# Last rows of a routed feed-forward kernel: tiles 13 and 14 of the last product taken through 16-bit parts and a DMA transpose, and the sum of tile 14 moved from GpSimd to VectorE

## The chip, the cores and the metric

One core of one Trainium2 chip runs the whole program. The metric is device time in microseconds (us) of one execution; the kernel before has a median of 179.65 us over three runs (179.34 to 179.88). Engines are named as the profile names them: PE is TensorE (matmul), PEld its weight load, DVE is VectorE, ACT is ScalarE, POOL is GpSimd, SP is SyncE, and a q behind a name is the engine's sequencer.

## What is computed

The input is 2048 tokens of 512 numbers. Each token goes to one of four experts (by its token id), and the result is added to the token; then a second layer with a binarised weight is added:

```python
x = x + _L0_xattn_ref(_layernorm(x), itok, ctx, ctx, ctx)
#   per expert e:  g = silu(h @ W[e].T); u = h @ W[e].T; y = (g * u) @ W[e].T, kept where the token is of expert e
x = x + _L0_ffn_ref(_layernorm(x), weight, bias)
#   h2 @ (where(weight >= 0, 1, -1) * mean(abs(weight), row)).T + bias
```

The layer norm has eps 1e-5. All inputs and the output are 32-bit floats.

## The kernel before

The tokens are sorted by expert and gathered into 16 tiles of 128 rows (`xs`, tiles 0 to 15). Work on experts goes by items (a tile with one expert), 19 of them, 0 to 18; `LAST_ITEM` is 18 and `LAST_TILE` is 15. For an item PE makes `product1` (into `ps_z`), ACT and DVE the gated product `gu` (`gate`), PE transposes it (`transpose_g`) and makes `product2` (into `ps_y`), and DVE adds that to the tile (`residual`). Each of these products is made of a high and a low part of its operands, since one 32-bit pass isn't precise enough: `make_..._hi` on ACT and `rest` on DVE make the two parts.

When all items that touch a tile j are done, its second layer starts: `stats2(j)` on DVE, `constants2(j)` on POOL (the reciprocal root `rs2`), `norm2(j)` on ACT (`h2`), `add_bias(j)` on POOL (into `xs`), then the last product (`product3...`) on PE, the scaling by `alpha2` on DVE into the one buffer `scaled`, the sum with `xs` on POOL into one of two `out_rows`, and an indirect DMA from POOL's queue that scatters the rows (the last two are `finish(j, half)`).

For the last product `h2` must be transposed. There are two ways in the code:

- Tiles 0 to 12 (`BY_DMA` is 13): ACT writes `h2` times `rs2` as a 16-bit high part (`make_part_hi`, L393), DVE the 16-bit remainder (`make_part_lo`, L615), SP issues one DMA transpose of both (L244), and PE multiplies by 16-bit signs (`product3_parts`, L848, 8 matmuls). There are two buffers `parts` and two `partsT`, by the parity of j, so tile 13 uses buffers 1 and tile 14 buffers 0.
- Tiles 13, 14 and 15: PE transposes `h2` (`transpose2`, L758, 4 matmuls of 128 columns), ACT makes the high part and DVE the remainder from PSUM, and PE multiplies by 32-bit signs (`product3`, L829 and L830, 8 matmuls, for tile 15 16 of half the columns).

The order of the work on every engine is the order in which the code is written; engines meet by semaphores that count. A wait stands ahead of its instruction, and everything behind it on that engine waits too. Tile 15 and item 18 end the program: item 18's second product is made in two halves of 256 columns (`ps_warm`, `ps_half`), so that DVE's sums and statistics of tile 15 (L713 to L717) start at the first half, and tile 15's last product is also in two halves (`ps_z`, `ps_gT`), followed on DVE by L729 and L732 for each half. The output rows of tile 15 are scattered from `h`. In this stretch DVE's `scale` (L631) for tiles 13 and 14 writes `scaled`, which it may only do when POOL's sum of the tile before (L315) has read it.

A few lines carry this:

```python
dve.wait_ge(s_m, j + 1)
at_least(dve, s_out, j)
v.scalar_tensor_tensor(scaled[:], ps[:], rs2[:, j:j + 1], alpha2[:], ALU.mult, ALU.mult)
...
g.tensor_tensor(out_rows[half][:], tile_of(xs, j), scaled[:], ALU.add).then_inc(s_out, 1)
```

Of the kernel before, what the change touches and what calls it, by code (L numbers as in the profile page):

```python
# [29 lines left out]
NT = T // P  # L30
# [6 lines left out]
LAST_ITEM, LAST_TILE = NI - 1, NT - 1  # L37
BY_DMA = NT - 3
UNIT = 2048.0


def xattn_ffn(nc, x, token_ids, ctx_t, weight, weight_t, bias, out):
# [5 lines left out]
    with ctx:  # L48
# [3 lines left out]
        def sem(name):  # L52
            return ctx.enter_context(nc.semaphore(name))
# [137 lines left out]
        def tile_of(buf, j):  # L191
            return buf[:, bass.ds(j * D, D)]
# [58 lines left out]
        def _(pool):  # L251
# [56 lines left out]
            def finish(j, half):  # L308

                if j >= 2:  # L310

                    pool.wait_ge(s_scattered[half], (j - half) * 8)
                pool.wait_ge(s_scaled, j + 1)
                pool.wait_ge(s_xb, j + 1)
                g.tensor_tensor(out_rows[half][:], tile_of(xs, j), scaled[:], ALU.add).then_inc(s_out, 1)  # L315
                pool.wait_ge(s_out, j + 1)
                scatter(out_rows[half], token_of[:, j:j + 1], half)

            def scatter(rows, places, half):
                pool.indirect_dma_start(  # L320
                    out=out, out_offset=bass.IndirectOffsetOnAxis(ap=places, axis=0),
                    in_=rows[:], in_offset=None).then_inc(s_scattered[half], 16)

# [25 lines left out]
            finish(LAST_TILE - 2, 1)  # L349
            finish(LAST_TILE - 1, 0)  # L350
            pool.wait_ge(s_out_last, 2)
            scatter(h, token_of[:, LAST_TILE:], 1)


        @block.scalar
        def _(act):
# [37 lines left out]

            def make_h2T_hi(j):
                act.wait_ge(s_h2T_ps, j - BY_DMA + 1)
                at_least(act, s_m, j)
                a.activation(h2T_hi[:], ps_h2T[:], ACT.Copy).then_inc(s_h2T_hi, 1)

            def norm2(j):  # L400
                act.wait_ge(s_stats2, j + 1)
                if j <= BY_DMA:
                    at_least(act, s_part_lo, j)
                else:
                    act.wait_ge(s_h2T_ps, j - BY_DMA)
                a.activation(h2[:], tile_of(xs, j), ACT.Identity, bias=mv2[:, j, 0:1], scale=-1.0).then_inc(s_h2, 1)  # L406
# [48 lines left out]
            for i in range(2, LAST_ITEM):  # L455
                body(i)
            make_silu(LAST_ITEM)
            make_gT_hi(LAST_ITEM, hT_hi)
            norm2(LAST_TILE - 1)
            make_h2T_hi(LAST_TILE - 2)  # L460
            act.wait_ge(s_h2T_ps, LAST_TILE - BY_DMA)
            a.activation(gT_hi[:], ps_h2T[:], ACT.Copy).then_inc(s_h2T_hi, 1)
            norm2(LAST_TILE)
            act.wait_ge(s_h2T_ps, NT - BY_DMA)
            act.wait_ge(s_m, LAST_TILE - 1)
            a.activation(h2T_hi[:], ps_hT[:], ACT.Copy).then_inc(s_h2T_hi, 1)
# [3 lines left out]
        def _(dve):  # L470
# [154 lines left out]

            def scale(j, ps=ps_m):

                dve.wait_ge(s_m, j + 1)
                at_least(dve, s_out, j)
                dve.wait_ge(s_rs2, j + 1)  # L630
                v.scalar_tensor_tensor(scaled[:], ps[:], rs2[:, j:j + 1], alpha2[:], ALU.mult, ALU.mult)\  # L631
                 .then_inc(s_scaled, 1)

            def gate(i):
# [64 lines left out]
            for i in range(2, LAST_ITEM):  # L699
                body(i)  # L700
            tile_17, tile_18 = (load(dve, item_tile, j, NT - 1) for j in (LAST_ITEM - 1, LAST_ITEM))
            gate(LAST_ITEM)
            residual(LAST_ITEM - 1, tile_17)
            stats2(LAST_TILE - 1)
            rest(hT_lo, ps_gT, hT_hi, s_gT_hi, s_gT_lo, LAST_ITEM)
            scale_normed(LAST_TILE - 3)
            rest(h2T_lo, ps_h2T, h2T_hi, s_h2T_hi, s_h2T_lo, 0)
            for n, (ps, cols) in enumerate(zip(y_halves, COL_HALVES)):
# [8 lines left out]
            v.bn_aggr(mv2[:, LAST_TILE], bn2[:, LAST_TILE:]).then_inc(s_stats2, 1)  # L717
            rest(gT_lo, ps_h2T, gT_hi, s_h2T_hi, s_h2T_lo, 1)
            add_bias(LAST_TILE)
            scale(LAST_TILE - 2)  # L720
            rest(h2T_lo, ps_hT, h2T_hi, s_h2T_hi, s_h2T_lo, 2)


            scale(LAST_TILE - 1, ps_y)
            dve.wait_ge(s_rs2, NT)
# [11 lines left out]
        def _(pe):  # L737
# [28 lines left out]
            def transpose2(j):
                pe.wait_ge(s_h2, j + 1)
                at_least(pe, s_h2T_lo, j - BY_DMA)
                transpose(ps_h2T, lambda b: h2[:, b * P:(b + 1) * P]).then_inc(s_h2T_ps, 1)

# [61 lines left out]

            def start_product3(j):
                if j == BY_DMA:
                    pe.wait_ge(s_sign, KD)
                pe.wait_ge(s_h2T_lo, j - BY_DMA + 1)
                pe.wait_ge(s_scaled, j)

            def product3_parts(j):

                if j == 0:
                    pe.wait_ge(s_sign16, KD)
                pe.wait_ge(s_partsT[j % 2], 16 * (j // 2 + 1))
                at_least(pe, s_scaled, j)
                for part in range(2):
                    for k in range(KD):
                        block = partsT[j % 2][:, part * D + k * P:part * D + (k + 1) * P]
                        last = t.matmul(ps_m[:], block, half_sign16[:, k], start=(part == 0 and k == 0),  # L848
                                        stop=(part == 1 and k == KD - 1))
                last.then_inc(s_m, 1)  # L850
# [44 lines left out]
            for n, (ps, cols) in enumerate(zip(y_halves, COL_HALVES)):  # L895
# [35 lines left out]
```

## Time and profile before

| | us |
|---|---|
| median of three runs (lowest, highest) | 179.65 (179.34, 179.88) |
| the profiled execution's own time | 179.77 |
| its span in the profile | 177.6 |
| PE busy | 163.9 |
| DVE busy | 126.9 |
| POOL busy | 109.8 |
| ACT busy | 80.7 |

The span is the part of the profiled execution that the profile covers, from its first instruction to its last; the 2.17 us between it and the execution's own time lie around it. Busy times are of the span. Start times below are us from the span's start. In a row of the timeline an instruction has its start, its duration, its engine, its line, what it writes and reads, and in brackets how long its engine sat idle before it and what ended that.

### The profile page before, as it was taken

To read this page: it belongs to the slowest core of one execution; us is meant where nothing else is said; L and a number is where in the kernel's file an instruction comes from. 1 tells how busy PE (TensorE), PEld (TensorE's weight loads), DVE (VectorE), ACT (ScalarE), POOL (GpSimd) and SP (SyncE) were. 2 spreads that over 40 slices of the span, in tenths; PEclk is the share of its full clock that TensorE was granted. 3 is DMA by queue.
4 is the path that set the end of the run, shared out by engine and by line. 5 is a ranking of instruction groups with operands and counts; after the bars stand their busy time and mean duration, and the time that the engine had idled before them with its cause. 6 is when DMAs were issued, how large, how long until landed. Compare 5 with 4: busy or idle time off the path is not lost.

```text
span 177.6 us, 3109 instructions
## 1 busy us (share of the span) xinstructions
PE 163.9 (92%) x815; PEld 122.3 (69%) x815; DVE 126.9 (71%) x253; ACT 80.7 (45%) x135; POOL 109.8 (62%) x168
## 2 busy tenths in 40 slices
PE   4998998799999899999999999999999999999940
PEld 1436786588886687777768687877778787878730
DVE  3989887785877749696967777575767757528880
ACT  5363667845475343444471725345272715223400
POOL 4176587883073666666695767777676754637682
PEclk9999999999999999999999999999999999999996
DMA  4949999642004313131313242131313132300113
GB/s 91 381 127 294 377 376 390 216 129 54 0 2 118 61 63 59 59 59 63 59 59 59 81 99 57 65 59 63 59 59 59 63 84 58 95 4 2 59 59 118
DMA packets 20431, 18.82 MB, mean 106 GB/s; under 512 B 15040, under 2 KB 15040, under 8 KB 20416
## 3 DMA queue, kind: packets, MB, share of 16 engines
q1 hardware_dynamic: 17856, 10.24, 21.1%
q0 software_dynamic: 2560, 8.39, 13.6%
q8 instruction: 8, 0.13, 0.3%
q14 instruction: 7, 0.06, 0.2%
HBM read 11.02 MB, written 4.20 MB: 86 GB/s over the span
## 4 chain that ended last, share of the span: by engine, by line
PE 69%; DMA 11%; DVE 6%; ACT 4%; issue 3%; POOL 2%; DVEq 1%; POOLq 1%; ACTq 0%; SPq 0%
PE ps_z L777 15%; PE ps_y L777 14%; PE ps_m L848 13%; PE ps_z L784 7%; PE ps_y L784 7%; DMA alpha_dram<-row_abs 5%; PE ps_gT L758 4%; PE ps_hT L758 4%; DMA raw<-raw 3%; DMA xs<-in_x,token_of 2%; POOL out_rows L315 1%; ACT h L369 1%; DVE bn L587 1%; PE ps_m L777 1%; DMA tid<-in_token_ids 1%
## 5 line engine op out<-in xcount | busy, mean ns | idle before, releaser
L385 ACT ACTIVATE gT_hi<-ps_gT 128x512 fp32r<-128x512 f32 x18 | 10.8, 598 | 43.9 <-PE ps_gT L758 43.9
L315 POOL TENSOR_TENSOR out_rows<-xs,scaled 128x512 f32<-128x512 f32 x15 | 19.6, 1307 | 15.5 <-issue 13.0
L283 POOL TENSOR_SCALAR var<-mv 128x1 f32<-128x1 f32 x35 | 10.7, 307 | 29.0 <-DVE mv L608 25.2
L848 PE MATMUL ps_m<-raw 128*128 128x512 f16 x104 | 24.6, 379 | 0.5 <-DMA raw<-raw 0.5
L615 DVE SCALAR_TENSOR_TENSOR raw<-h,rs,raw 128x512 f16<-128x512 f32 x13 | 11.9, 915 | 16.4 <-ACT raw L393 16.4
L275 POOL DMA_INDIRECT xs<-in_x,token_of x16 | 17.3, 1082 | 9.3 <-DVE token_of L540 5.3
L777 PE MATMUL ps_z<-ct_hi,hT_hi 128*128 x72 | 21.2, 416 | 1.9 <-issue 1.6
L601 DVE TENSOR_TENSOR xs<-ps_y,xs 128x512 f32 x18 | 12.4, 692 | 14.6 <-PE ps_y L784 13.3
L286 POOL TENSOR_TENSOR rs<-var,minus_half 128x1 f32<-128x1 f32 x35 | 20.6, 589 | 2.9
L777 PE MATMUL ps_y<-ct_hi,gT_hi 128*128 x72 | 22.2, 429 | 0.3 <-DVE xs L601 0.3
L784 PE MATMUL ps_y<-ct_hi,gT_lo 128*128 x72 | 19.6, 394 | 0.0
L784 PE MATMUL ps_z<-ct_hi,hT_lo 128*128 x72 | 19.6, 394 | 0.0
L777 PE MATMUL ps_y<-ct_lo,gT_hi 128*128 x72 | 19.4, 391 | 0.0
L777 PE MATMUL ps_z<-ct_lo,hT_hi 128*128 x72 | 19.4, 391 | 0.0
L306 POOL TENSOR_TENSOR xs<-xs,bias_bc 128x512 f32<-128x512 f32 x15 | 19.1, 1272 | 0.0
L406 ACT ACTIVATE h<-xs,mv 128x512 f32<-128x512 f32 x16 | 11.6, 724 | 16.5 <-DVE mv L608 16.2
L320 POOL DMA_INDIRECT out_rows_dram<-out_rows,token_of x15 | 15.5, 1036 | 4.3 <-POOL out_rows L315 4.3
L638 DVE SCALAR_TENSOR_TENSOR gu<-ps_z,rs_in,silu 128x512 f32<-128x512 f32 x18 | 13.3, 741 | 5.4 <-ACT silu L377 4.2
L848 PEld LDWEIGHTS ps_m<-raw 128*128 128x128 f16 x104 | 10.1, 98 | 10.0 <-issue 0.7
L777 PEld LDWEIGHTS ps_y<-ct_hi,gT_hi 128*128 128x128 f32 x72 | 13.1, 189 | 3.9 <-ACT gT_hi L385 0.7
L369 ACT ACTIVATE h<-xs,mv 128x512 f32 (+1 forms) x19 | 13.7, 720 | 4.2 <-DVE mv L589 3.9
L777 PEld LDWEIGHTS ps_y<-ct_lo,gT_hi 128*128 128x128 f32 x72 | 13.5, 188 | 3.0
(156 smaller groups left out, 299.4 us busy)
## 6 DMA issues: line engine op xcount, KB each, us to landing
raw<-in_ctx_t SPq DMA_DIRECT2D x4, 1024.0 KB, 8.0
w_raw<-in_weight SPq DMA_DIRECT2D x1, 1024.0 KB, 13.4
wt_raw<-in_weight_t SPq DMA_DIRECT2D x1, 1024.0 KB, 16.5
xs<-in_x,token_of POOLq DMA_INDIRECT x16, 5.1
bias_bc<-in_bias SPq DMA_DIRECT2D x1, 256.0 KB, 17.6
alpha<-alpha_dram SPq DMA_DIRECT2D x1, 256.0 KB, 4.9
out_rows_dram<-out_rows,token_of POOLq DMA_INDIRECT x15, 2.8
raw<-raw SPq DMA_TRANSPOSE x13, 3.0
```

The source lines that it names most:

```text
L275: pool.indirect_dma_start(out=xs[:, j * D:(j + 1) * D], out_offset=None, in_=x, in_offset=bass.IndirectOffsetOnAxis(ap=token_of[:, j:j + 1 ...
L286: g.tensor_tensor(rs[:, j:j + 1], var[:, j:j + 1], minus_half[:], ALU.pow).then_inc(s_rs, 1)
L306: g.tensor_tensor(tile_of(xs, j), tile_of(xs, j), bias_bc[:], ALU.add).then_inc(s_xb, 1)
L315: g.tensor_tensor(out_rows[half][:], tile_of(xs, j), scaled[:], ALU.add).then_inc(s_out, 1)
L320: pool.indirect_dma_start(out=out, out_offset=bass.IndirectOffsetOnAxis(ap=places, axis=0), in_=rows[:], in_offset=None).then_inc(s_scatte ...
L369: a.activation(h[:], tile_of(xs, tile), ACT.Identity, bias=mv1[:, j, 0:1], scale=-1.0).then_inc(s_h, 1)
L601: v.tensor_tensor(tile_of(xs, tile), ps[:], tile_of(xs, tile), ALU.add).then_inc(s_x1, 1)
L638: v.scalar_tensor_tensor(gu[:], z_bank(i)[:], rs1_in[:, i:i + 1], silu[:], ALU.mult, ALU.mult)\
L758: last = t.transpose(ps[:, b * P:(b + 1) * P], src(b), identity[:])
L777: last = t.matmul(ps[:, cols], hi[:, k * P:(k + 1) * P], block, start=(start and k == 0), stop=(stop and k == KD - 1))
L784: last = t.matmul(ps[:, cols], lo[:, k * P:(k + 1) * P], block, start=False, stop=(stop and k == KD - 1))
L848: last = t.matmul(ps_m[:], block, half_sign16[:, k], start=(part == 0 and k == 0), stop=(part == 1 and k == KD - 1))
```

## The change

`BY_DMA` goes from 13 to 15, so tiles 13 and 14 take the first way as well; only tile 15 is transposed on PE. Three things come with it. The part steps of tiles 13 and 14 are written into the last stretch of ACT and DVE, and `transpose2`, `make_h2T_hi` and the two `rest` steps that belonged to the second way are taken out. The product of tile 14 goes to `ps_y`, as before. And tile 14's sum is made by DVE: it scales `ps_y` into `silu` instead of `scaled`, adds that to `xs` in place, and signals `s_out_14`, on which POOL waits before it scatters straight from `xs`.

```diff
-BY_DMA = NT - 3
+BY_DMA = NT - 1
@@ gpsimd
             finish(LAST_TILE - 2, 1)
-            finish(LAST_TILE - 1, 0)
+            pool.wait_ge(s_out_14, 1)
+            scatter(tile_of(xs, LAST_TILE - 1), token_of[:, LAST_TILE - 1:LAST_TILE], 0)
             pool.wait_ge(s_out_last, 2)
-            scatter(h, token_of[:, LAST_TILE:], 1)
+            scatter(h[:], token_of[:, LAST_TILE:], 1)
@@ scalar
+            make_part_hi(LAST_TILE - 2)
             make_silu(LAST_ITEM)
             make_gT_hi(LAST_ITEM, hT_hi)
             norm2(LAST_TILE - 1)
-            make_h2T_hi(LAST_TILE - 2)
-            act.wait_ge(s_h2T_ps, LAST_TILE - BY_DMA)
-            a.activation(gT_hi[:], ps_h2T[:], ACT.Copy).then_inc(s_h2T_hi, 1)
+            make_part_hi(LAST_TILE - 1)
             norm2(LAST_TILE)
-            act.wait_ge(s_h2T_ps, NT - BY_DMA)
-            act.wait_ge(s_m, LAST_TILE - 1)
+            act.wait_ge(s_h2T_ps, 1)
             a.activation(h2T_hi[:], ps_hT[:], ACT.Copy).then_inc(s_h2T_hi, 1)
@@ vector
+            make_part_lo(LAST_TILE - 2)
             gate(LAST_ITEM)
             residual(LAST_ITEM - 1, tile_17)
             stats2(LAST_TILE - 1)
             rest(hT_lo, ps_gT, hT_hi, s_gT_hi, s_gT_lo, LAST_ITEM)
             scale_normed(LAST_TILE - 3)
-            rest(h2T_lo, ps_h2T, h2T_hi, s_h2T_hi, s_h2T_lo, 0)
+            make_part_lo(LAST_TILE - 1)
...
-            rest(gT_lo, ps_h2T, gT_hi, s_h2T_hi, s_h2T_lo, 1)
             add_bias(LAST_TILE)
-            scale(LAST_TILE - 2)
-            rest(h2T_lo, ps_hT, h2T_hi, s_h2T_hi, s_h2T_lo, 2)
-            scale(LAST_TILE - 1, ps_y)
+            scale_normed(LAST_TILE - 2)
+            rest(h2T_lo, ps_hT, h2T_hi, s_h2T_hi, s_h2T_lo, 0)
+            dve.wait_ge(s_m, LAST_TILE)
+            v.tensor_tensor(silu[:], ps_y[:], alpha2[:], ALU.mult).then_inc(s_scaled, 1)
+            dve.wait_ge(s_scaled, LAST_TILE)
+            dve.wait_ge(s_xb, LAST_TILE)
+            v.tensor_tensor(tile_of(xs, LAST_TILE - 1), tile_of(xs, LAST_TILE - 1), silu[:], ALU.add)\
+             .then_inc(s_out_14, 1)
@@ tensor
             product1(LAST_ITEM, e_18)
-            transpose2(LAST_TILE - 2)
             product2(LAST_ITEM - 1, e_17)
...
-            transpose2(LAST_TILE - 1)
-            start_product3(LAST_TILE - 2)
-            product3(ps_m, h2T_hi, h2T_lo).then_inc(s_m, 1)
+            product3_parts(LAST_TILE - 2)
             pe.wait_ge(s_h2, NT)
             transpose(ps_hT, lambda b: h2[:, b * P:(b + 1) * P]).then_inc(s_h2T_ps, 1)
             pe.wait_ge(s_x1, LAST_ITEM)
-            pe.wait_ge(s_h2T_lo, LAST_TILE - BY_DMA)
-            product3(ps_y, gT_hi, gT_lo).then_inc(s_m, 1)
-            pe.wait_ge(s_h2T_lo, NT - BY_DMA)
+            product3_parts(LAST_TILE - 1, ps_y)
+            pe.wait_ge(s_sign, KD)
+            pe.wait_ge(s_h2T_lo, 1)
```

PE, from the second half of item 18's product (`ps_half`) on; `ps_m` takes tile 13, `ps_y` tile 14, `ps_z` tile 15. Before:

```order
L784 MATMUL ps_half<-ct_hi,hT_lo 128x256 x4
L758 MATMUL ps_h2T<-ident,h 128x128 [waits s_h2T_lo,s_h2]
L758 MATMUL ps_h2T<-ident,h 128x128 x3
L829 MATMUL ps_m<-half_sign,h2T_hi 128x512 [waits s_scaled,s_h2T_lo,s_sign]
L830 MATMUL ps_m<-half_sign,h2T_lo 128x512
```

and now:

```order
L768 MATMUL ps_half<-ct_hi,hT_lo 128x256 x4
L827 MATMUL ps_m<-raw 128x512 [waits s_scaled,s_partsT1]
L827 MATMUL ps_m<-raw 128x512 x7
L747 MATMUL ps_hT<-ident,h 128x128 [waits s_h2]
L747 MATMUL ps_hT<-ident,h 128x128 x3
L827 MATMUL ps_y<-raw 128x512 [waits s_partsT0,s_x1]
L827 MATMUL ps_y<-raw 128x512 x7
L813 MATMUL ps_z<-half_sign,h2T_hi 128x256 [waits s_h2T_lo,s_sign]
```

The transposes of tiles 13 and 14 are gone from PE, both products wait for a DMA transpose (`s_partsT1`, `s_partsT0`), and tile 15's product is queued behind tile 14's.

DVE, from the remainder of item 18's transposed `gu` (`hT_lo`) to the statistics of tile 15. Before:

```order
L593 TENSOR_TENSOR hT_lo<-ps_gT,hT_hi 128x512 [waits s_gT_hi]
L624 TENSOR_TENSOR scaled<-ps_m,alpha 128x512 [waits s_out,s_m]
L593 TENSOR_TENSOR h2T_lo<-ps_h2T,h2T_hi 128x512 [waits s_h2T_hi]
L713 ISA [waits s_y,s_x1]
L713 TENSOR_TENSOR xs<-ps_warm,xs 128x256
```

and now:

```order
L585 TENSOR_TENSOR hT_lo<-ps_gT,hT_hi 128x512 [waits s_gT_hi]
L616 TENSOR_TENSOR scaled<-ps_m,alpha 128x512 [waits s_out,s_m]
L607 SCALAR_TENSOR_TENSOR raw<-h,rs,raw 128x512 [waits s_part_hi,s_partsT0]
L698 ISA [waits s_y,s_x1]
L698 TENSOR_TENSOR xs<-ps_warm,xs 128x256
```

The remainder of tile 14's parts (L607, `raw` is the memory that `parts` uses) stands where the remainder of tile 13's transpose stood, ahead of tile 15's sums.

POOL, its end, from the sum of tile 13. Before:

```order
L315 TENSOR_TENSOR out_rows<-xs,scaled 128x512 [waits s_xb,s_scaled,s_scattered1]
L320 DMA out_rows_dram<-out_rows,token_of 2048x512 [waits s_out]
L315 TENSOR_TENSOR out_rows<-xs,scaled 128x512 [waits s_xb,s_scaled,s_scattered0]
L320 DMA out_rows_dram<-out_rows,token_of 2048x512 [waits s_out]
L320 DMA out_rows_dram<-h,token_of 2048x512 [waits s_out_last]
```

and now:

```order
L316 TENSOR_TENSOR out_rows<-xs,scaled 128x512 [waits s_xb,s_scaled,s_scattered1]
L321 DMA out_rows_dram<-out_rows,token_of 2048x512 [waits s_out]
L321 DMA out_rows_dram<-xs,token_of 2048x512 [waits s_out_14]
L321 DMA out_rows_dram<-h,token_of 2048x512 [waits s_out_last]
```

POOL has three scatters in a row behind one sum, where it had sum and scatter twice and then a scatter.

## Rows read from the trace of the kernel before

**Rows 1.** The page: the chain that ended last, its shares by engine.
```profile
PE 69%; DMA 11%; DVE 6%; ACT 4%; issue 3%; POOL 2%; DVEq 1%; POOLq 1%; ACTq 0%; SPq 0%
```

**Rows 2.** The chain in order of time (start, us, what), its end.
```profile
155.87 0.44 PE ps_h2T L758 x4
...
159.05 0.44 PE ps_gT L758 x4
159.49 1.73 PE ps_m L848 x8
...
163.57 0.49 PE ps_half L784 x4
```

**Rows 3.** The timeline of POOL: sums (L315) and scatters (L320), tiles 12 to 15.
```profile
163.08 1.29 POOL L315 TENSOR_TENSOR out_rows<-xs,scaled 128x512 f32<-128x512 f32 x1
...
167.74 1.30 POOL L315 TENSOR_TENSOR out_rows<-xs,scaled 128x512 f32<-128x512 f32 x1 [1.14 <-issue]
169.32 1.04 POOL L320 DMA_INDIRECT out_rows_dram<-out_rows,token_of  x1 [0.29 <-POOL out_rows L315]
170.39 1.27 POOL L315 TENSOR_TENSOR out_rows<-xs,scaled 128x512 f32<-128x512 f32 x1
171.94 0.98 POOL L320 DMA_INDIRECT out_rows_dram<-out_rows,token_of  x1 [0.28 <-POOL out_rows L315]
173.23 0.96 POOL L320 DMA_INDIRECT out_rows_dram<-h,token_of  x1 [0.30 <-issue]
```

**Rows 4.** The timeline of DVE from the last gate (L638) on.
```profile
156.68 0.75 DVE L638 SCALAR_TENSOR_TENSOR gu<-ps_z,rs_in,silu 128x512 f32<-128x512 f32 x1 [1.56 <-ACT silu L377]
...
160.76 0.18 DVE L608 BATCH_NORM_AGGREGATE mv<-bn 128x2 f32<-128x6 f32 x1
...
164.26 0.42 DVE L713 TENSOR_TENSOR xs<-ps_half,xs 128x256 f32 x1 [0.52 <-PE ps_half L784]
...
165.18 0.21 DVE L717 BATCH_NORM_AGGREGATE mv<-bn 128x2 f32<-128x12 f32 x1
...
166.86 0.74 DVE L631 SCALAR_TENSOR_TENSOR scaled<-ps_m,rs,alpha 128x512 f32<-128x512 f32 x1
167.53 0.69 DVE L593 TENSOR_TENSOR h2T_lo<-ps_hT,h2T_hi 128x512 fp32r<-128x512 f32 x1
169.13 0.75 DVE L631 SCALAR_TENSOR_TENSOR scaled<-ps_y,rs,alpha 128x512 f32<-128x512 f32 x1 [0.91 <-POOL out_rows L315]
...
170.30 1.66 DVE L732 TENSOR_TENSOR h<-xs,gu 128x256 f32<-128x256 f32 x1
171.88 0.47 DVE L729 SCALAR_TENSOR_TENSOR gu<-ps_gT,rs,alpha 128x256 f32<-128x256 f32 x1
172.39 0.42 DVE L732 TENSOR_TENSOR h<-xs,gu 128x256 f32<-128x256 f32 x1
```

**Rows 5.** The timeline from tile 12's aggregate to its DMA transpose.
```profile
146.24 0.18 DVE L608 BATCH_NORM_AGGREGATE mv<-bn 128x2 f32<-128x6 f32 x1
...
148.27 0.89 DVE L615 SCALAR_TENSOR_TENSOR raw<-h,rs,raw 128x512 f16<-128x512 f32 x1 [1.27 <-ACT raw L393]
...
149.22 1.23 SPq L244 DMA_TRANSPOSE raw<-raw  x1
```

**Rows 6.** The DMA transposes (L244), time to landing.
```profile
DMA to landing us min/median/max: 3.0/3.0/5.4
```

**Rows 7.** The timeline around tile 11's low part: POOL and DVE at one time.
```profile
139.23 1.26 POOL L306 TENSOR_TENSOR xs<-xs,bias_bc 128x512 f32<-128x512 f32 x1
...
140.15 0.89 DVE L615 SCALAR_TENSOR_TENSOR raw<-h,rs,raw 128x512 f16<-128x512 f32 x1 [1.27 <-ACT raw L393]
...
140.58 0.52 POOL L283 TENSOR_SCALAR var<-mv 128x1 f32<-128x1 f32 x1
```

**Rows 8.** The timeline of a gather's issue on POOL beside DVE's L494.
```profile
33.31 2.49 DVE L494 TENSOR_TENSOR ct_lo<-raw,ct_hi 128x512 fp32r<-128x512 f32 x4
33.62 1.20 POOL L275 DMA_INDIRECT xs<-in_x,token_of  x1 [0.30 <-issue]
```

More of the change, by code:

```diff
@@ L157, in xattn_ffn @@
         s_xb, s_xb_last, s_out_last = sem("s_xb"), sem("s_xb_last"), sem("s_out_last")
+        s_out_14 = sem("s_out_14")
         s_scattered = [sem("s_scattered0"), sem("s_scattered1")]
@@ L316, in finish @@
                 pool.wait_ge(s_out, j + 1)
-                scatter(out_rows[half], token_of[:, j:j + 1], half)
+                scatter(out_rows[half][:], token_of[:, j:j + 1], half)
             def scatter(rows, places, half):
@@ L321, in scatter @@
                     out=out, out_offset=bass.IndirectOffsetOnAxis(ap=places, axis=0),
-                    in_=rows[:], in_offset=None).then_inc(s_scattered[half], 16)
+                    in_=rows, in_offset=None).then_inc(s_scattered[half], 16)
             pool.wait_ge(s_token_of, 1)
@@ L393, in make_part_hi @@
                 a.activation(parts[j % 2][:, 0:D], h2[:], ACT.Identity, scale=rs2[:, j:j + 1]).then_inc(s_part_hi, 1)
[L395 to L398, printed above, removed]
             def norm2(j):
                 act.wait_ge(s_stats2, j + 1)
[L402 to L405, printed above, removed]
+                at_least(act, s_part_lo, j)
                 a.activation(h2[:], tile_of(xs, j), ACT.Identity, bias=mv2[:, j, 0:1], scale=-1.0).then_inc(s_h2, 1)
@@ L624, in scale_normed @@
                 v.tensor_tensor(scaled[:], ps_m[:], alpha2[:], ALU.mult).then_inc(s_scaled, 1)
[L626 to L632, printed above, removed]
             def gate(i):
@@ L764, in transpose1 @@
                 transpose(ps_hT, lambda b: h[:, b * P:(b + 1) * P]).then_inc(s_hT_ps, 1)
[L766 to L769, printed above, removed]
             def by_hi(ps, hi, ct, expert, start=False, stop=False, cols=slice(0, D), prepared=None):
@@ L831, in product3, with product3_parts @@
                 return last
[L833 to L839, printed above, removed]
+            def product3_parts(j, ps=ps_m):
                 if j == 0:
@@ L843, in product3_parts @@
                 pe.wait_ge(s_partsT[j % 2], 16 * (j // 2 + 1))
-                at_least(pe, s_scaled, j)
+                if j < LAST_TILE - 1:
+                    at_least(pe, s_scaled, j)
                 for part in range(2):
@@ L847, in product3_parts @@
                         block = partsT[j % 2][:, part * D + k * P:part * D + (k + 1) * P]
-                        last = t.matmul(ps_m[:], block, half_sign16[:, k], start=(part == 0 and k == 0),
+                        last = t.matmul(ps[:], block, half_sign16[:, k], start=(part == 0 and k == 0),
                                         stop=(part == 1 and k == KD - 1))
```

## The prediction

> **What bounds the kernel now.** I read the shares of the chain that ended last first: PE has 69% of it, POOL 2% [rows 1]. So up to the last items the kernel goes as fast as PE issues, and work taken off PE there moves the end, as long as nothing else is late. Then the chain in order of time: through item 18 PE's pieces stand end to end, to 164.06 us [rows 2]. Behind that the timelines show who hands on. Tile 15's sum and statistics on DVE end at 165.39 and lead over ACT and PE to its low part, `h2T_lo`, at 167.53 [rows 4]. But the last scatter isn't released by that. POOL does sum, scatter, sum, scatter, scatter without a pause from 167.74 on [rows 3]. DVE's scaling of tile 14 idles 0.91 us for POOL's sum of tile 13, since both use `scaled`. And DVE's first L732, half a tile, takes 1.66 us where the second takes 0.42 [rows 4]: it began at 170.30, POOL's sum of tile 14 at 170.39, ran to 171.66 [rows 3], and L732 ended 0.30 later. Both its inputs lie in SBUF, and it stood still while POOL summed. The last scatter starts at 173.23, 0.29 after the one before ended; from there the span needs 4.37 us more, which the change doesn't touch. So I look for the new start of that scatter.
>
> **PE, up to tile 14's product.** The transpose of tile 13 is gone: 0.44 us [rows 2], and all that follows is earlier by as much, if the new part steps don't hold it up. They stand ahead of the last gate. For tile 12, aggregate to low part goes from 146.24 to 149.16, 2.92 us [rows 5]. Tile 13's aggregate starts 8.12 later like everything of its round, at 154.36, so its low part would end at 157.28 and the gate behind it (0.75, overlapping by 0.07) at 157.96 instead of 157.43 [rows 4]. PE needs it at 159.05 - 0.44 = 158.61 [rows 2]: hidden, with 0.65 to spare. The same steps put tile 13's transposed parts at 157.34 + 3.0 = 160.3 [rows 5, 6], and PE wants them at 163.62, when the halves of item 18 end. Its product then takes 1.73 [rows 2], till 165.35, where transpose and product took till 166.2. That PE time isn't the limit: next it waits for tile 15.
>
> **DVE, tile 14's low part and tile 15's statistics.** Tile 14's aggregate moves from 160.76 [rows 4] to 160.32. By the same 2.92 its low part runs from 162.35 to 163.24. It is new ahead of tile 15's first sum, which could start at 162.4 otherwise, so DVE now sets this stretch: four steps of 0.46 each (164.26 to 165.18 is two [rows 4]) from 163.17 bring the aggregate of tile 15 to 165.01, 0.17 before today's 165.18. Nearly all of the 0.44 is given back here. ACT, PE's transposes and ACT's high part follow at unchanged distances, so PE's transposes of tile 15 end at 166.47 (today they begin 1.02 after the aggregate and take 0.44), and `h2T_lo` runs from 167.36 to 168.05.
>
> **PE, tile 14.** SP issues its DMA transpose at 163.30 (0.06 after the low part [rows 5]), landed at 166.30 with the usual 3.0 [rows 6], 0.17 before PE is ready. The product takes 1.73, from 166.47 to 168.20; tile 15's follows, its first half done at about 169.14.
>
> **DVE, the end.** It scales tile 14 from 168.40 (PE's end plus 0.20, as 164.06 to 164.26 [rows 2, 4]). Then: 0.70 to the sum in SBUF (0.67 and a handover of 0.03), 0.62 to tile 15's L729, 0.51 to L732, 0.35 to the second L729, 0.51 and 0.42 to the end, by the rows of these instructions [rows 4], the sum taken as 0.69 like the 512-column instruction there. That is 3.11: 171.51. The first L732 counts 0.42, because POOL no longer sums beside it. With 0.29 till POOL starts [rows 3] the last scatter could go at 171.80.
>
> **POOL, the end.** Tile 13 is scaled from 166.69 to 167.36, POOL's sum starts 0.14 later (today 167.60 to 167.74) at 167.50, its scatter 1.58 behind at 169.08. The next two follow at 1.04 + 0.29 and once more at 1.29 [rows 3]: 171.70. So POOL's and DVE's ways meet within 0.1, and DVE's counts: 171.80 against 173.23, a gain of 1.43. The separate waits (SP's for `s_m`, ACT's for freed parts) are over long before and cost nothing. One SP transfer more for each of two tiles is in the landing time.
>
> **The sum.** 179.77 - 1.43 = 178.34 for the profiled execution, which stands 0.12 above the median; so 178.3 in round numbers beside 179.65. The ends for what no row shows: the handover from DVE to the scatter between 0.14 and 0.29 (POOL's own way then limits, 0.1 less), the wait for tile 14's transposed parts between 3.0 and 5.4.
>
> **Who gets the port.** The value I trust least is 162.35 to 163.24. Each low part of the rounds waits for POOL: tile 11's started at 140.15, POOL's bias sum ended at 140.49, the low part at 141.04, and POOL's next instruction took 0.52 [rows 7]. Here what follows on POOL is not that small instruction but the sum of tile 12, 163.08 today with no idle time ahead [rows 3], 162.64 then. If it goes first, the low part ends at 163.93 + 0.55 = 164.48, 1.24 late. Rows 7 say that the waiting DVE goes first; L732 at 170.30 lost against a POOL sum recorded 0.09 later [rows 3, 4]. I side with rows 7, the same pair of instructions. The Trainium skill, "SBUF — State Buffer", section "SBUF: two separate sides", calls the port pair an exclusive lock held by whichever starts first; by that DVE has it here and the sum stays, though L732's row doesn't obey it to the letter.
>
> **The rivals.**
> 1. The port is lost. All from tile 14's low part on is 1.24 late: scatter at 173.04, 179.5. For it L732; against it rows 7. 0.13.
> 2. **Slower:** the port is lost, and tile 14's DMA transpose (on the wire some 1.2 to 2.5 us after its issue at 164.54) meets the scatter of tile 12, issued at 164.2. PE waits for the landing with tile 15's product queued behind. With 0.75 more to land the scatter is at 173.6, 180.0; with the 5.4 of the slowest transpose [rows 6], at 175.3, 181.7. I price it at 180.9. It decides from 3.4 us to landing. For it, that transposes can take 5.4; against it, 3.0 is their median and it needs two things. 0.07.
> 3. The port is won, but the transpose lands late all the same: up to 5.4 gives 168.70, the scatter at 174.0, 180.4; nothing is left of the gain from 4.6 on. A small delay costs only what exceeds 0.17. 0.08, in halves below and above 179.6.
> 4. DVE's new sum in SBUF holds up the scatter's issue. A gather's issue beside such an instruction took 1.20 [rows 8], a scatter's beside the second L732 0.98 [rows 3, 4], so the rows give between nothing and 0.25, of which 0.1 is free. If instead it stands still for the whole instruction, the scatter of tile 13 loses 0.7 and that of tile 14 up to 0.4: 178.9 to 179.3. 0.08. The Trainium skill's page "SBUF — State Buffer", section "Who interferes with whom", says that a DVE instruction with two SBUF inputs contends with a GpSimd instruction that reads SBUF; taken strictly this case would be the rule, and the second L732 beside a scatter's issue speaks against it.
> That the change doesn't do what it says isn't open: the order shows both transposes and one POOL sum gone.
>
> **How the numbers follow.** The measurement can tell 0.3%, 0.54 us, from no change: faster is below 179.1, slower above 180.2. My forecast, 178.3, has 0.64, all of it faster (its own range 177.9 to 178.8). Rival 1 is within. Rival 2 counts as slower. Rival 3: 0.02 faster, 0.02 within, 0.04 slower. Rival 4: 0.05 faster, 0.03 within. Faster 0.71, same 0.18, slower 0.11. The range goes from 177.9 to 179.7: it takes in rivals 1 and 4 and leaves out rival 2, half of rival 3, and a little of the forecast below.
>
> **What would show it.** Right: `h` of tile 15 on DVE twice 0.42; no idle of DVE ahead of tile 14's scaling for POOL; three scatters on POOL 1.3 apart, the last at 171.7 to 172.0; tile 14's low part about 0.9 long, ended near 163.2; tile 15's aggregate near 165.0; PE going from tile 15's transposes straight into tile 14's product. Wrong: that low part 2.1 long (rival 1); PE idle for `partsT` (2, 3); a scatter's issue of 1.5 or more on POOL (4); and a gate at which PE stands near 158.6, which would say that the part steps of tile 13 weren't hidden.

## The result, and the profile after

The changed kernel took 177.96 us (median of four runs, 177.55 to 178.38), the kernel before 179.76 (median of four, 179.34 to 180.65). The ratio is 0.9883 with a 95% interval of 0.9853 to 0.9914, so 1.5 to 2.6 us faster, 2.1 in the middle. The two medians themselves lie 1.80 us apart; the ratio isn't their quotient. The forecast was 1.35 us faster: the direction was right and the size too small. 179.65 times the ratio is 177.55, below the range given (177.9 to 179.7); the median of 177.96 itself is 0.06 inside its lower end.

The profiled execution of the changed kernel took 178.38 us and has a span of 176.4. The chain in order of time, its last pieces (start, us, what):

```profile
156.17 1.83 PE ps_y L761 x8
158.00 0.94 PE ps_y L768 x4
...
162.63 0.06 DVE raw L607
...
164.24 0.42 DVE xs L698
...
165.39 0.73 ACT h L400
...
167.64 1.28 POOL out_rows L316
168.92 0.28 issue
169.20 1.04 POOL out_rows_dram L321
170.24 0.30 issue
170.54 0.96 POOL out_rows_dram L321
171.50 0.39 issue
171.89 1.19 POOLq L48
```

The chain leaves PE at 158.94, where it stayed on PE to 164.06 before [rows 2]: DVE's residual, the low part of tile 14 and tile 15's sums lead now. The chain names POOL's queue for its last piece, which covers the issue of the last scatter; the timeline says more exactly that this scatter waited for DVE's last `h` (L721). These are the timelines of POOL and DVE from there on:

```profile
161.68 1.30 POOL L307 TENSOR_TENSOR xs<-xs,bias_bc 128x512 f32<-128x512 f32 x1
162.93 1.74 POOL L316 TENSOR_TENSOR out_rows<-xs,scaled 128x512 f32<-128x512 f32 x1
...
169.20 1.04 POOL L321 DMA_INDIRECT out_rows_dram<-out_rows,token_of  x1 [0.29 <-POOL out_rows L316]
170.54 0.96 POOL L321 DMA_INDIRECT out_rows_dram<-xs,token_of  x1 [0.30 <-issue]
172.12 0.96 POOL L321 DMA_INDIRECT out_rows_dram<-h,token_of  x1 [0.62 <-DVE h L721]
```

```profile
153.21 0.69 DVE L593 TENSOR_TENSOR xs<-ps_y,xs 128x512 f32 x1 [1.89 <-PE ps_y L768]
...
157.52 0.74 DVE L622 SCALAR_TENSOR_TENSOR gu<-ps_z,rs_in,silu 128x512 f32<-128x512 f32 x1
...
159.17 0.69 DVE L593 TENSOR_TENSOR xs<-ps_y,xs 128x512 f32 x1 [0.91 <-PE ps_y L768]
...
162.63 0.90 DVE L607 SCALAR_TENSOR_TENSOR raw<-h,rs,raw 128x512 f16<-128x512 f32 x1 [0.65 <-ACT raw L395]
163.45 0.41 DVE L698 TENSOR_TENSOR xs<-ps_warm,xs 128x256 f32 x1
...
165.15 0.21 DVE L702 BATCH_NORM_AGGREGATE mv<-bn 128x2 f32<-128x12 f32 x1
...
168.69 0.69 DVE L709 TENSOR_TENSOR silu<-ps_y,alpha 128x512 f32<-128x512 f32 x1 [0.51 <-PE ps_y L827]
169.42 0.69 DVE L712 TENSOR_TENSOR xs<-xs,silu 128x512 f32<-128x512 f32 x1
170.03 0.48 DVE L718 SCALAR_TENSOR_TENSOR gu<-ps_z,rs,alpha 128x256 f32<-128x256 f32 x1
170.54 0.46 DVE L721 TENSOR_TENSOR h<-xs,gu 128x256 f32<-128x256 f32 x1
170.92 0.47 DVE L718 SCALAR_TENSOR_TENSOR gu<-ps_gT,rs,alpha 128x256 f32<-128x256 f32 x1
171.42 0.42 DVE L721 TENSOR_TENSOR h<-xs,gu 128x256 f32<-128x256 f32 x1
```

And on PE and SP's queue, what stands around the product of tile 14:

```profile
163.59 1.23 SPq L245 DMA_TRANSPOSE raw<-raw  x1
...
166.17 0.66 PE L747 MATMUL ps_hT<-ident,h 128*128 128x128 f32 x4 [0.51 <-ACT h L400]
...
166.77 1.89 PE L827 MATMUL ps_y<-raw 128*128 128x512 f16 x8
```

What the reader is to see: DVE no longer idles for POOL ahead of tile 14's scaling; the two halves of tile 15's sum take 0.46 and 0.42, where the first took 1.66 [rows 4]; POOL's scatters follow a single sum [rows 3]. And DVE went first with the low part of tile 14: it took 0.90, and POOL's sum of tile 12, recorded from 162.93, took 1.74 instead of 1.29.

To compare two executions I need a common point, because they reach the tail at different times. DVE's residual of item 16 (line L601 before, L593 after) is the last work of its kind that the change leaves alone. In the kernel before it stands here in the timeline of DVE, with the residual of item 17 behind it:

```profile
152.91 0.69 DVE L601 TENSOR_TENSOR xs<-ps_y,xs 128x512 f32 x1 [1.89 <-PE ps_y L784]
...
159.31 0.69 DVE L601 TENSOR_TENSOR xs<-ps_y,xs 128x512 f32 x1 [1.88 <-PE ps_y L784]
```

So the changed execution came to this point 0.30 us later (153.21), and from there its last scatter starts 18.91 us later (172.12), against 20.32 before (173.23 - 152.91): 1.41 us saved, by this way of counting.

### The profile page after: what moved, and what is told of

It is laid out like the page before. It is cut to its first block, busy times and chain, and to the rows that moved or that the text cites. A ratio compares the mean times of both kernels' runs of the same rounds, so it can differ in the third digit from the quotient of the medians.

```text
span 176.4 us, 3098 instructions
## 1 busy us (share of the span) xinstructions
PE 164.0 (93%) x807; PEld 120.4 (68%) x807; DVE 126.7 (72%) x254; ACT 81.1 (46%) x135; POOL 108.5 (61%) x167
## 2 busy tenths in 40 slices
DMA packets 22543, 19.34 MB, mean 110 GB/s; under 512 B 17152, under 2 KB 17152, under 8 KB 22528
## 4 chain that ended last, share of the span: by engine, by line
PE 68%; DMA 11%; DVE 7%; issue 4%; ACT 3%; POOL 2%; DVEq 1%; POOLq 1%; SPq 0%; ACTq 0%
PE ps_y L761 16%; PE ps_z L761 15%; PE ps_m L827 12%; PE ps_z L768 7%; PE ps_y L768 7%; DMA alpha_dram<-row_abs 5%; PE ps_hT L747 4%; PE ps_gT L747 4%; DMA raw<-raw 3%; DMA xs<-in_x,token_of 2%; DVE bn L579 1%; POOL out_rows_dram L321 1%; PE ps_m L761 1%; DMA tid<-in_token_ids 1%; ACT h L371 1%
## 5 line engine op out<-in xcount | busy, mean ns | idle before, releaser
L316 POOL TENSOR_TENSOR out_rows<-xs,scaled 128x512 f32<-128x512 f32 x14 | 18.7, 1338 | 14.7 <-issue 12.2
L827 PE MATMUL ps_m<-raw 128*128 128x512 f16 x112 | 26.5, 379 | 0.5 <-DMA raw<-raw 0.5
L607 DVE SCALAR_TENSOR_TENSOR raw<-h,rs,raw 128x512 f16<-128x512 f32 x15 | 13.7, 915 | 18.3 <-ACT raw L395 18.3
L276 POOL DMA_INDIRECT xs<-in_x,token_of x16 | 16.7, 1041 | 9.3 <-DVE token_of L532 5.3
L593 DVE TENSOR_TENSOR xs<-ps_y,xs 128x512 f32 x18 | 12.4, 692 | 13.6 <-PE ps_y L768 12.4
L827 PEld LDWEIGHTS ps_m<-raw 128*128 128x128 f16 x112 | 10.8, 98 | 10.8 <-issue 0.7
L321 POOL DMA_INDIRECT out_rows_dram<-out_rows,token_of x14 | 14.5, 1039 | 4.0 <-POOL out_rows L316 4.0
L761 PEld LDWEIGHTS ps_z<-ct_lo,hT_hi 128*128 128x128 f32 x72 | 13.5, 188 | 3.0
```

Of the source, the lines that this page charges most:

```text
L276: pool.indirect_dma_start(out=xs[:, j * D:(j + 1) * D], out_offset=None, in_=x, in_offset=bass.IndirectOffsetOnAxis(ap=token_of[:, j:j + 1 ...
L321: pool.indirect_dma_start(out=out, out_offset=bass.IndirectOffsetOnAxis(ap=places, axis=0), in_=rows, in_offset=None).then_inc(s_scattered ...
L607: v.scalar_tensor_tensor(parts[j % 2][:, D:], h2[:], rs2[:, j:j + 1], parts[j % 2][:, 0:D], ALU.mult, ALU.subtract).then_inc(s_part_lo, 1)
L761: last = t.matmul(ps[:, cols], hi[:, k * P:(k + 1) * P], block, start=(start and k == 0), stop=(stop and k == KD - 1))
L827: last = t.matmul(ps[:], block, half_sign16[:, k], start=(part == 0 and k == 0), stop=(part == 1 and k == KD - 1))
```

## Experiments

Ratios are to the kernel before in the same batch, in parentheses the 95% interval. In the table, "point" is the residual's start, "tail" the time from it to the start of the last scatter, "rest" the profiled execution's own time less that start. These starts count from the span's start, so "rest" holds what the span has behind the last scatter and also all time around the span, of which the profile doesn't say whether it lies ahead of the first instruction or behind the last. "Around" is the mean, over all recorded executions of the kernel (their number in parentheses), of an execution's own time less its span; the spans are recorded to 0.1.

| kernel | median us | ratio | point | tail | rest | around |
|---|---|---|---|---|---|---|
| before, first profile | | | 152.91 | 20.32 | 6.54 |  |
| changed, first profile | 177.96 | 0.9883 (0.9853, 0.9914) | 153.21 | 18.91 | 6.26 | 1.96 (4) |
| r1 changed again | 177.77 | 0.9910 (0.9889, 0.9930) | 152.71 | 18.92 | 6.25 | 1.96 (6) |
| r2 sum only | 178.17 | 0.9938 (0.9916, 0.9959) | 152.95 | 19.34 | 6.28 | 1.94 (7) |
| r3 parts only | 178.92 | 0.9967 (0.9953, 0.9981) | 152.74 | 19.90 | 6.49 | 2.19 (12) |
| r4 before again | 179.42 | 1.0000 (0.9988, 1.0013) | 152.75 | 20.32 | 6.54 | 2.20 (12) |
| r5 one more on POOL | 178.44 | 0.9937 (0.9914, 0.9959) | 153.18 | 18.98 | 6.45 | 2.10 (6) |
| r6 from out_rows | 178.01 | 0.9919 (0.9899, 0.9940) | 152.76 | 18.91 | 6.26 | 1.96 (6) |
| r7 transpose late | 182.19 | 1.0148 (1.0113, 1.0183) | 153.05 | 22.84 | 6.26 | 1.94 (4) |
| r8 tile 13 only | 177.78 | 0.9901 (0.9879, 0.9923) | 152.71 | 18.84 | 6.29 | 1.97 (6) |
| r9 short distance | 178.31 | 0.9940 (0.9919, 0.9960) | 152.61 | 19.35 | 6.35 | 2.05 (5) |
| r10 long distance | 181.60 | 1.0120 (1.0085, 1.0156) | 152.61 | 22.53 | 6.46 | 1.85 (2) |
| r11 transpose 1 us late | 179.42 | 1.0016 (0.9995, 1.0037) | 152.53 | 20.55 | 6.26 | 1.92 (10) |
| r12 before, one fewer | 179.41 | 0.9992 (0.9973, 1.0011) | 152.47 | 20.32 | 6.41 | 2.07 (12) |
| r13 changed, one fewer | 177.60 | 0.9884 (0.9865, 0.9903) | 152.93 | 18.92 | 6.35 | 1.98 (5) |

The kernel before also ran beside each batch: its "around" is 2.20 (24), 2.21 (11), 2.20 (14) and 2.20 (17).

**r1, r4: both kernels once more.** No edit.

> The changed kernel, timed once more beside the kernel before. Theory A (the sum over the tail is complete: 1.4 us, and the 2.1 us of the first ratio are the spread of single executions, which were 179.34 to 180.65 before and 177.55 to 178.38 after): 1.2 to 1.7 us faster, ratio 0.990 to 0.993. Theory B (the change also saves 0.5 us or more somewhere outside the tail, which the sum left out): 1.9 us or more faster again, ratio 0.989 or less.

> The kernel before against itself, for the spread of such a comparison. Both theories: ratio 1.000; its interval says what a ratio of this program can tell. Theory A wants it at least 0.002 wide to either side, theory B narrower.

The changed kernel is 1.6 us faster here (1.3 to 2.0), within theory A. The kernel before against itself gives 1.0000, with an interval of 0.0013 to either side where theory A wanted at least 0.002: of 12 and 24 executions it is narrower than the six of r1 allow. The tails are those of the first profiles to 0.01 us: 20.32 against 18.92, a saving of 1.40. What differs between executions of one kernel is the point, 153.21 and 152.71 for the changed kernel: half a microsecond from the stretches that the change doesn't touch. But the rest differs as well, 6.54 against 6.25. So 1.40 in the tail and 0.28 in the rest make 1.69, in both pairs. Neither theory was whole: A left out 0.28, B asked for 0.5.

All recorded executions split it the same way. The mean span is 177.2 over 24 executions of the kernel before and 175.8 over the six of r1, 1.4 apart, and the time around the span has a mean of 2.20 against 1.96, 0.24 apart. So nearly all of the 0.28 is time around the span. With the spans as the traces hold them (177.55 before, 176.42 after) the span runs 4.32 on from the start of the last scatter before and 4.30 after.

**r2: the sum alone; r3: the parts alone.** r2 is the kernel before with

```diff
-            finish(LAST_TILE - 1, 0)
+            pool.wait_ge(s_out_14, 1)
+            scatter(tile_of(xs, LAST_TILE - 1), token_of[:, LAST_TILE - 1:LAST_TILE], 0)
...
-            scale(LAST_TILE - 1, ps_y)
...
+            v.scalar_tensor_tensor(silu[:], ps_y[:], rs2[:, LAST_TILE - 1:LAST_TILE], alpha2[:], ALU.mult, ALU.mult)
...
+            v.tensor_tensor(tile_of(xs, LAST_TILE - 1), tile_of(xs, LAST_TILE - 1), silu[:], ALU.add)
```

and r3 the changed kernel with

```diff
-            pool.wait_ge(s_out_14, 1)
-            scatter(tile_of(xs, LAST_TILE - 1), token_of[:, LAST_TILE - 1:LAST_TILE], 0)
+            finish(LAST_TILE - 1, 0)
...
+            scale_normed(LAST_TILE - 1, ps_y)
```

> The kernel before, with tile 14's sum made by DVE in place and POOL only scattering it; tiles 13 and 14 still transposed on PE. Theory A: tile 14's product ends on PE at 168.54 as before, DVE scales from 168.74 and is through its chain 3.18 us later, so the last scatter starts near 172.2 instead of 173.23: 1.0 us faster, ratio 0.994. L732 takes 0.42 both times. Theory B: also about 1.0 if the rest comes from the transposes, 1.5 or more if it hangs on the scatter from xs.

> The changed kernel with tile 14's sum back on POOL (out_rows, scaled). Theory A: DVE's scaling of tile 14 waits for POOL's sum of tile 13 again, POOL's sum of tile 14 holds up DVE's first L721 again (1.6 us or so), the last scatter near 173.0: 0.2 us faster, ratio 0.999. Theory B: 0.7 us or more faster, ratio 0.996 or less.

The sum alone takes 0.98 off the tail (expected 1.0), the parts alone 0.42 (expected 0.2). 0.98 and 0.42 are the 1.40 of both. The ratio of r3, 0.9967, lies between the two theories (0.999 and 0.996): with the rest it is about 0.5 us faster. The 0.2 that the expectation missed is on the timeline. Tile 15's aggregate starts 11.94 behind the point (164.68 - 152.74), in the kernel before 12.27 (165.18 - 152.91): 0.33 earlier where 0.17 was forecast; and DVE's scaling of tile 13 takes 0.68 where the one with `rs2` took 0.74. The 0.28 of the rest goes with the sum: r2 has 6.28, r3 6.49. In r3 the old pattern stands again, on the timeline of DVE and POOL:

```profile
168.55 0.69 DVE L615 TENSOR_TENSOR scaled<-ps_y,alpha 128x512 f32<-128x512 f32 x1 [0.83 <-POOL out_rows L316]
...
169.79 1.58 DVE L715 TENSOR_TENSOR h<-xs,gu 128x256 f32<-128x256 f32 x1
169.80 1.28 POOL L316 TENSOR_TENSOR out_rows<-xs,scaled 128x512 f32<-128x512 f32 x1
```

The wait for POOL stands again (0.83), and so does a sum of half a tile that takes 1.58 beside POOL's. In r2, which keeps the PE transposes, neither does: DVE's scaling of tile 14 waits for PE (0.51), and the two half sums take 0.47 and 0.42. So both come with tile 14's sum on POOL, not with the transposes. r2, on DVE:

```profile
168.78 0.75 DVE L728 SCALAR_TENSOR_TENSOR silu<-ps_y,rs,alpha 128x512 f32<-128x512 f32 x1 [0.51 <-PE ps_y L839]
...
170.69 0.47 DVE L741 TENSOR_TENSOR h<-xs,gu 128x256 f32<-128x256 f32 x1
...
171.59 0.42 DVE L741 TENSOR_TENSOR h<-xs,gu 128x256 f32<-128x256 f32 x1
```

**r7, r11: tile 14's DMA transpose later.** In the changed kernel, SP waits ahead of that transpose; r7 for tile 15's aggregate, r11 for tile 15's sum (`s_x1, NI + 1`).

```diff
                 at_least(sp, s_m, j - 1)
+                if j == LAST_TILE - 1:
+                    sp.wait_ge(s_stats2, NT)
```

> The changed kernel with SP's DMA transpose of tile 14 held back until tile 15's aggregate (165.36 on DVE in the first profile, where the low part ended at 163.53). My sum says that PE has 0.1 to 0.2 us to spare and the rest counts one to one, since tile 15's product is queued behind: landing 1.8 us later, last scatter 1.6 to 1.8 us later, time 179.4 to 179.6, no gain left against the kernel before. If the end were set by POOL's own three scatters, it would cost at most 1.3.

> The changed kernel with SP's DMA transpose of tile 14 held back until DVE's sum of tile 15 (164.66 in the first profile), 1.1 us later than it was issued. One to one: it lands 1.1 us later, PE's wait ahead of tile 14's product grows from 0.1 to 1.2, and the last scatter is 1.1 later, time 1.1 us more than the changed kernel, if the transfer isn't slowed and TensorE keeps its clock. In the run with the later transpose it landed 0.9 us slower beside tile 12's scatter, and after 2.6 us idle the granted clock fell to 0.5 from 170.2; if either happens here, 1.8 us or more.

r11, timeline:

```profile
164.06 1.23 SPq L247 DMA_TRANSPOSE raw<-raw  x1
...
164.27 1.04 POOL L323 DMA_INDIRECT out_rows_dram<-out_rows,token_of  x1 [0.29 <-POOL out_rows L318]
...
167.76 1.89 PE L829 MATMUL ps_y<-raw 128*128 128x512 f16 x8 [1.63 <-DMA raw<-raw]
```

The transpose was issued 11.53 us behind the point (164.06 - 152.53), in the first profile of the changed kernel 10.38 (163.59 - 153.21): 1.15 later. PE's product starts 15.23 behind the point instead of 13.56 (166.77 - 153.21), 1.67 later; so 0.5 came from the transfer itself: 3.7 us from issue to the product (3.6 to landing), where the changed kernel has 3.18 (3.0 to landing). It met tile 12's scatter. In the changed kernel the DMA engines stand still between the two transfers, in r11 they are busy through that stretch (windows of 0.3 us, busy time of PE, PEld, DVE, ACT and POOL, then granted clock, DMA share, GB/s; the changed kernel's first):

```profile
166.20:166.50 0.30, 0.30 (x3) 0.30 (x4) 0.29 (x1) 0.00 (x0) 0.22 (x2) 1.00 0.00 0
```

```profile
166.40:166.70 0.30, 0.00 (x0) 0.00 (x0) 0.30 (x1) 0.30 (x1) 0.25 (x1) 1.00 0.79 230
```

The tail grew by 1.63, one to one with the product's start, and the whole gain is gone (ratio 1.0016). r7, timeline and windows, the columns as above:

```profile
165.28 1.23 SPq L247 DMA_TRANSPOSE raw<-raw  x1
...
169.25 2.71 PE L829 MATMUL ps_y<-raw 128*128 128x512 f16 x8 [2.60 <-DMA raw<-raw]
```

```profile
168.50:169.20 0.70, 0.00 (x0) 0.00 (x0) 0.00 (x0) 0.00 (x0) 0.41 (x2) 1.00 0.04 8
...
170.00:171.00 1.00, 1.00 (x5) 0.35 (x3) 0.00 (x0) 0.00 (x0) 0.06 (x1) 0.58 0.41 160
171.00:172.00 1.00, 1.00 (x5) 0.64 (x4) 0.00 (x1) 0.00 (x0) 0.00 (x0) 0.50 0.27 102
```

4.0 us from issue to the product, 2.60 of idle PE, and then a granted clock of 0.5, the 1.2 GHz level, while the eight matmuls took 2.71 instead of 1.89. The tail grew by 3.93 where my one-to-one count said 1.6 to 1.8: 2.64 because the product starts later (16.20 behind the point instead of 13.56), 0.82 because it takes longer, and the other 0.5 behind it, where DVE waits 0.39 for tile 15's first half from PE. Two things were missed, as r11's expectation then said: the slower transfer and the lower clock.

**r8: only tile 13 by parts.** `BY_DMA = NT - 2`, tile 14 transposed on PE as before, with DVE's sum.

```diff
             by_lo(ps, hT_lo, e_18, cols=cols).then_inc(s_y, 1)
             transpose2(LAST_TILE - 1)
-            start_product3(LAST_TILE - 2)
-            product3(ps_m, h2T_hi, h2T_lo).then_inc(s_m, 1)
+            product3_parts(LAST_TILE - 2)
```

> Only tile 13 by parts and DMA (tile 14 transposed on PE as before), with DVE's sum of tile 14. The low part of tile 14 is out of the way of tile 15's sums on DVE. My sum: these wait for PE again, the aggregate of tile 15 comes 0.3 to 0.4 us earlier than in the changed kernel, PE does tile 14's product (1.83) from about 0.35 earlier, and the last scatter starts 0.2 to 0.4 us earlier: ratio to the kernel before 0.988 to 0.990. Rival (the gain hangs on all transposes being off PE): 0.4 us slower than the changed kernel, ratio 0.993.

The tail is 18.84, 0.08 less than r1's, not 0.2 to 0.4; the ratios can't be told apart. PE began tile 14's product 0.30 earlier than in r1 (13.26 behind the point), but the 32-bit product took 0.2 of that back: DVE starts on tile 14 at 15.38 behind the point, in r1 at 15.48 (168.19). DVE's scaling with `rs2` and the rest of the end took another 0.02.

**r5, r6, r9, r10, r12, r13: where the 0.28 us of the rest come from.** r5 adds `g.memset(unused[:], 0.0)` early on POOL to the changed kernel. r6 lets DVE write the sum of tile 14 to `out_rows[0]`, once the scatter of tile 12 from there has landed, and POOL scatter it from there:

```diff
-            v.tensor_tensor(tile_of(xs, LAST_TILE - 1), tile_of(xs, LAST_TILE - 1), silu[:], ALU.add)
+            v.tensor_tensor(out_rows[0][:], tile_of(xs, LAST_TILE - 1), silu[:], ALU.add)
```

r9 adds `pool.wait_ge(s_scaled, NT)` ahead of the changed kernel's scatter of tile 14, r10 a wait for tile 14's landed scatter ahead of the last one in the kernel before. r12 and r13 move one memset (`ones_col`) from POOL to DVE, in the kernel before and in the changed one.

> The changed kernel with one small memset of an unused tensor early on POOL, where it idles. In four profiles the time around the span was 1.97 to 1.98 us where POOL has one instruction fewer, and 2.17 to 2.23 us where it hasn't. Theory C (that 0.2 us hangs on the number of POOL's instructions): 2.2 us around the span, 0.2 us slower than the changed kernel. Theory D (it hangs on how the end runs, on what is scattered from where or how far apart): 1.97 us, no difference.

> The changed kernel with DVE's sum of tile 14 written to out_rows0, and scattered from there, where the changed kernel has xs. Theory E (the 0.2 us around the span hang on the source of the scatter): 2.2 us around the span. Otherwise 1.97, and no difference from the changed kernel: the wait for the scatter of tile 12 from out_rows0 ended long before.

> The changed kernel, where POOL's scatter of tile 14 also waits for DVE's first scaling of tile 15, so that it is issued 0.3 us later, 1.3 us ahead of the last one instead of 1.6; the last one is issued when it was. Theory D (the 0.2 us around the span hang on the distance of the last two scatters): 2.2 us around the span, 0.2 us slower than the changed kernel. If they hang on who makes tile 14's sum: 1.95, and no difference.

> The kernel before, with the last scatter held back until tile 14's scatter has landed: it is issued some 1.5 us later, 2.8 us or more behind the other. Theory D: 1.95 us around the span in place of 2.17 to 2.21, so it is slower by 1.3 instead of 1.5. If it hangs on who makes the sum: 2.2 around the span.

> The kernel before with one memset (ones_col) made by DVE instead of POOL, early, where both wait: POOL has 160 instructions in the order, as the changed kernel, and the tail is unchanged. From the last scatter's start to the end of the execution, 6.46 to 6.54 us in the profiles with POOL's sum of tile 14 (161 instructions or more), 6.25 to 6.35 with DVE's (160), 6.45 in the one with DVE's sum and 161. Theory C (the number counts): 6.25 to 6.35 here, 0.2 us faster than before. Theory F (who makes the sum counts, and 6.45 was chance): 6.5.

> The changed kernel with the same memset made by DVE: 159 instructions on POOL. Theory C as a step between 160 and 161: 6.25 from the last scatter to the end, the changed kernel's time or a little less, if the start gains. Theory C in proportion: 6.05, and 0.2 us faster, the fastest version so far (ratio 0.989 or less).

Where tile 14 is scattered from isn't it (r6: rest 6.26). The distance of the last two scatters doesn't explain it either: r9 had them 1.27 apart and a rest of 6.35, r10 3.5 apart and 6.46. (r9's last scatter was itself 0.43 later, which I had not foreseen: tile 14's was issued 0.75 later instead of 0.3, and the last one queued behind its issue. r10's was 2.2 later, where I had expected 1.5.) r10 needs a second look, because its two parts moved against each other. The time around the span is 1.85, the lowest of all and under the 1.95 of theory D; but the span runs 4.64 on from the start of the last scatter, where all other profiles have 4.29 to 4.33. So some of the time around the span may lie behind it, which no run shows.

For the number of POOL's instructions the means over all executions say more than the rest of one profile, which strays. One more goes with 0.14 (r5: 2.10 for 1.96), one fewer in the kernel before with 0.13 (r12: 2.07 for 2.20). But one fewer in the changed kernel gives nothing (r13: 1.98 in the mean of five; its profile, with a rest of 6.35, is the highest of them). Nor is the count all of it. r5 has as many instructions on POOL as the kernel before and is 0.10 below it; r12 has as many as the changed kernel and is 0.11 above it. So the count and the maker of the sum each seem to go with a part of the 0.24, theories C and F would each explain about half, and r9, with one wait more, has 2.05. The cause stays open. r5's median is 0.67 above r1's, more than the rest explains; its point was 0.47 later in the profile, and whether the added memset did that isn't known.

r13 has the lowest median, 177.60, but its interval overlaps with r1's, and its profile is no shorter from the point on than the changed kernel's. I can't call it faster.

## Why the prediction was right and wrong

**The sum up to the last scatter was right**: 1.43 forecast, 1.40 and 1.41 measured, and r2 and r3 show its two parts. By its steps, with the 0.30 by which the profiled execution is late at the point taken off:

- PE one transpose shorter up to the residual of item 17: 0.44 forecast, and DVE's residual of item 17 moved by 0.44 (159.17 - 153.21 = 5.96 behind the point, before 159.31 - 152.91 = 6.40). Tile 13's part steps ahead of the gate cost PE nothing: its pieces in the chain stand end to end to 158.94, and the gate ended at 157.52 + 0.74 - 0.30 = 157.96, as forecast.
- Who goes first. Forecast: DVE, and the low part ends at 163.24. Measured 163.53 - 0.30 = 163.23. POOL waited instead (1.74). Rows 7 were the better witness than the one L732, and rival 1 falls, and rival 2 with it.
- Tile 15's aggregate: forecast 165.01, measured 164.85. The four steps are not all 0.46: the second L698 (164.24) followed its predecessor (163.90) after 0.34; it doesn't read what that one writes. PE's transposes of tile 15 were 0.16 earlier than forecast for that.
- Tile 14's product: forecast 166.47, measured 166.77 - 0.30 = 166.47. Here the 0.16 went again. PE's transposes of tile 15 ended at 166.61 (166.17 and the 0.44 of such a group), the DMA transpose, issued at 163.59, landed 3.0 later at 166.6, and the product started at 166.77. In r11 and r7 too, where PE certainly waits for it, the product starts 0.1 to 0.2 behind the landing; so this transpose was now what PE waited for. The text had PE's transposes as the last to end. The exact 166.47 is therefore in part luck.
- DVE from there: 3.11 forecast, 3.15 measured (168.69 to 171.84), and 0.28 to POOL. Last scatter 171.80 forecast, 171.82 measured.
- POOL's own way was forecast 0.1 ahead of DVE's and was 0.3 ahead: its second and third scatter start 1.58 apart, and it idled 0.62 where 0.30 is the usual handover. DVE's way counted, as forecast.
- Rival 4 fell: the scatter's issue beside DVE's sum took 1.04 as ever. The rule named there (the Trainium skill, "SBUF — State Buffer", section "Who interferes with whom": two SBUF inputs contend with a GpSimd instruction that reads SBUF) agrees with POOL's sum in this trace, 1.74 us for 1.29. That a scatter's issue would fall under it was my reading; that section of the Trainium skill itself infers that a `tensor_tensor` takes only the read side of the shared ports, while generating descriptors needs the write side. The 1.04 agrees with that.

**The step that failed is "179.77 - 1.43 = 178.34 for the profiled execution"**: it carries the time around the span over unchanged, a term put at nothing without a reason. It fell by 0.25 us in the profiled executions and from 2.20 to 1.96 in the mean of all. "From there the span needs 4.37 us more, which the change doesn't touch" held by itself: 4.32 before (4.37 comes from the rounded span) and 4.30 after. With the measured 0.28 the sum would have been 1.69 and the time 177.96. What makes the difference isn't settled (r5, r6, r9, r10, r12, r13).

**The other 0.4 us.** With that term right the time would still have been just inside the range. What lies between 1.69 and the 2.1 of the first ratio fits the spread of single executions: that ratio is of four runs a side, and one of the four before, 180.65, is the highest of all 82 executions of that kernel on record. Its interval holds 1.69, and the repeat with six and 24 runs gave 1.6. The range's lower end was drawn around the steps alone; it took in neither a change of the rest nor that two medians of four differ by some tenths from chance.

**Rival 3** didn't happen: the transpose landed after its usual 3.0. r11 and r7 made it happen, and up to the point where the gain is used up it was priced well. It said that nothing is left of the gain when the transpose lands at 167.90; in r11 the product started at 15.23 behind the point, which is 168.1, and the gain was gone. Beyond that it was priced too low: 3.0 us to landing became 3.6 (r11) and 3.8 (r7) when the transfer met a scatter, and with PE idle for 2.6 us the granted clock then fell to the 1.2 GHz level (r7).

## What to carry to other kernels

Of 1.40 us in the tail, 0.98 came from taking one 1.3 us sum off POOL at the very end: POOL had no pause there, DVE waited for it through the shared buffer, and DVE's own half sum stood still beside it. So look for an instruction that takes four times as long as its twin (1.66 and 0.42 here), and for two engines that pass one buffer to and fro. Count such a tail from a common point in both traces, since executions of one kernel reached it up to 0.5 us apart. Compare the time around the span too, over all executions, before it is taken as unchanged. And a range for a sum of 1 to 2 us needs room for it and for the spread of the medians, even where the sum of the steps comes out to 0.03.

## What the runs showed of the hardware

- Who goes first, DVE or POOL, judged by the durations: DVE's low part with two SBUF inputs, recorded 0.35 us ahead of the end of POOL's bias sum, went ahead of POOL's next sum, which took 1.74 instead of 1.29 us. Where POOL's sum is recorded 0.01 to 0.09 us behind a DVE sum, POOL went first (1.58 and 1.66 us for 0.42).
- POOL's 128x1 power beside DVE's sum of two SBUF tensors took 1.00 instead of 0.57 us, where DVE's was recorded first. In the kernel before POOL's was recorded first (166.04 and 166.25), and both kept their time:

```profile
166.21 0.69 DVE L629 TENSOR_TENSOR xs<-xs,bias_bc 128x512 f32<-128x512 f32 x1 [0.86 <-ACT h L400]
166.34 1.00 POOL L287 TENSOR_TENSOR rs<-var,minus_half 128x1 f32<-128x1 f32 x1
```

- After 2.60 us without a matmul the granted clock fell to the 1.2 GHz level 0.9 us into the next product (r7); after 1.63 us it stayed at 2.4 (r11, in the profiled execution; two of its ten executions took 180.5 and 182.1 us, which no profile explains).
- A DMA transpose of 128x1024 16-bit values took 3.0 us from issue to landing, and 3.6 and 3.8 us when it met a scatter (r11, r7).
